# A Flamingo block of cross-attention and dense experts: host-transposed context, its split on GpSimd, and feed-forward work in blocks

**Profile.** The page is one execution under the profiler, slowest core; times in us unless marked ns, Lnnn a source line. Parts: engine busy times, 40 slices in busy tenths (PEclk is TensorE's granted clock), DMA queues, the critical chain, the costliest instruction groups (busy, mean ns, idle before and its releaser), DMA issues.

```text
span 1945.2 us, 33535 instructions
## 1 busy us (share of the span) xinstructions
PE 1868.9 (96%) x10552; PEld 1677.9 (86%) x10552; DVE 1401.7 (72%) x2290; ACT 846.9 (44%) x1613; POOL 1104.7 (57%) x839
## 2 busy tenths in 40 slices
PE   4999999999999978999999999998999999999998
PEld 4999999999999977888888888887888888888887
DVE  3677777777777666777776776779777677677767
ACT  3676766767676663332332332234223233233232
POOL 3233232323323266877777777779677777777753
PEclk8999999999999988999999999999999999999999
DMA  5002020110101021322112112112321211212211
GB/s 161 16 25 62 15 65 14 55 34 35 53 19 50 13 77 53 103 66 65 44 64 65 46 62 65 53 37 95 123 72 60 65 45 63 65 43 65 62 47 49
DMA packets 47483, 110.39 MB, mean 57 GB/s; under 512 B 12872, under 2 KB 12872, under 8 KB 47424
## 3 DMA queue, kind: packets, MB, share of 16 engines
q1 hardware_dynamic: 47424, 109.63, 18.0%
HBM read 98.61 MB, written 11.01 MB: 56 GB/s over the span
## 4 chain that ended last, share of the span: by engine, by line
PE 83%; DVE 5%; issue 5%; ACT 3%; POOL 2%; DMA 1%; SPq 0%; ACTq 0%; POOLq 0%; DVEq 0%
PE bank L681 31%; PE scores L656 28%; PE bank L534 14%; PE scores L599 3%; PE bank L622 3%; PE bank L609 3%; DVE queries L819 1%; ACT queries L1033 1%; POOL xres L1252 1%; DVE neg_max L838 1%; DVE probsT L768 1%; DMA ctx_raw<-in_ctx 1%; PE bank L541 1%; ACT probs L1060 0%; DMA w_raw<-in_L_xattn_Wq 0%
## 5 line engine op out<-in xcount | busy, mean ns | idle before, releaser
L681 PE MATMUL bank<-w2s,hs 128*128 128x512 f32 x2688 | 693.8, 394 | 5.8 <-issue 4.1
L656 PE MATMUL scores<-xs,w1s 128*128 128x448 f32 x2688 | 622.5, 367 | 0.1
L681 PEld LDWEIGHTS bank<-w2s,hs 128*128 128x128 f32 x2688 | 504.4, 188 | 101.5 <-issue 5.1
L656 PEld LDWEIGHTS scores<-xs,w1s 128*128 128x128 f32 x2688 | 508.1, 189 | 64.7 <-issue 0.4
L1150 ACT ACTIVATE h_full<-h_sum,b1T 128x448 f32<-128x448 f32 x256 | 171.8, 671 | 773.2 <-DVE h_sum L906 773.2
L925 DVE TENSOR_TENSOR acc<-bank,acc 128x512 f32<-128x512 f32 x434 | 298.8, 688 | 180.0 <-PE bank L681 178.7
L906 DVE TENSOR_TENSOR h_sum<-scores,h_sum 128x448 f32<-128x448 f32 x448 | 273.1, 621 | 127.9 <-PE scores L656 126.6
L768 DVE TENSOR_TENSOR hs<-h_full,hs 128x448 fp32r<-128x448 f32 x256 | 278.5, 1088 | 6.4 <-ACT hs L1151 5.2
L1218 POOL TENSOR_SCALAR probs<-probs,row_inv 112x750 f32<-112x750 f32 x64 | 140.9, 2202 | 243.4 <-DVE row_inv L844 243.4
L1288 POOL CAST w1s<-w_stage 128x768 fp32r<-128x768 f32 x64 | 53.5, 835 | 220.0 <-PE scores L656 219.9
L1151 ACT ACTIVATE hs<-h_sum,b1T 128x448 fp32r<-128x448 f32 x256 | 167.7, 655 | 0.0
(11 more groups left out here) (108 smaller groups left out, 2125.9 us busy)
## 6 DMA issues: line engine op xcount, KB each, us to landing
w_stage<-in_L_ffn_w SPq DMA_DIRECT2D x128, 512.0 KB, 3.5
ctx_raw<-in_ctx SPq DMA_DIRECT2D x48, 250.0 KB
xa<-in_x SPq DMA_DIRECT2D x16, 224.0 KB, 4.6
xres<-in_x SPq DMA_DIRECT2D x16, 224.0 KB, 2.7
x_scratch<-xres SPq DMA_DIRECT2D x16, 224.0 KB, 2.3
xt_scratch<-yT SPq DMA_DIRECT2D x16, 224.0 KB, 3.1
x_raw<-xt_scratch SPq DMA_DIRECT2D x4, 896.0 KB, 7.2
x_tile<-x_scratch SPq DMA_DIRECT2D x7, 256.0 KB, 2.8
```

Source lines behind the costliest of these rows:

```text
L656: mm = pe.matmul(mb[BANK_OF[name]][:, 0:TH], w1s[j % 2][:, s, W_OF[name], kc, :], xs[:, i, m, kc, :], start=n == 0, stop=n == 5)
L681: mm = pe.matmul(bank[:, :], hs[j % 2][:, s, ht, t * P:(t + 1) * P], w2s[j % 2][:, m, ht, :], start=n == 0, stop=n == 5)
```

**Old kernel.**

| | before |
|---|---|
| time, median of 3 | 1943.13 us (1940.43 to 1947.77) |
| the profiled execution's own time | 1947.09 us |
| its span | 1945.2 us, mean granted clock 0.987 |
| TensorE busy | 1868.9 us (96%) |
| VectorE busy | 1401.7 us (72%) |
| ScalarE busy | 846.9 us |
| GpSimd busy | 1104.7 us |

**Computes.**

```python
x = x + tanh(g_xattn) * xattn(layernorm(x), ctx)       # x (8, 224, 512), ctx (8, 750, 512), fp32
x = x + tanh(g_ffn) * ffn(layernorm(x))
# xattn: 8 heads of 64
q, k, v = x @ Wq, ctx @ Wk, ctx @ Wv
out = softmax(q @ k.T / 8) @ v @ Wo + bo
# ffn: 8 experts, every token goes through all of them; hidden width 1024
h = gelu(einsum('nd,edh->neh', xf, w1) + b1)
y = einsum('neh,ehd->ned', h, w2) + b2
out = (y * norm_g[:, None, None]).sum(axis=1)          # norm_g from an RMS-normed gate
```

**Change tried.** The host hands the context over transposed, in halves of 376 and 374 keys. For the later batches GpSimd rounds and subtracts it from SBUF, for batch 0 ScalarE and VectorE do. Items `C` thus leave TensorE and its banks. The weights come in eight pieces (items `N`), three of them split by ScalarE and VectorE and five by GpSimd, and the loads of the head are reordered. All three plans have new orders. In the feed-forward stage a step does its seven products and then the seven tiles of the step before; at the turn to the second half of the tokens the tiles come first. Results are written over the accumulators and stored from there, and three tiles instead of two are loaded ahead.

```diff
--- before.py
+++ after.py
-CR = 3
 SK = NK // 3
 HALVES = [(0, 376), (376, NK)]
+HK = 376
...
@@ -87,32 +89,35 @@
 
 
 HEAD_PLAN = plan("""
-    L0.0 L0.1 A0.0 A0.1 C0 C1 X0 C2 X1 C3 C4 K0.0.0 C5 K0.0.1 Q0.0 K0.1.0 S0.0 S0.1 V0.0 V0.1 K0.1.1 M0.0 M0.1
-    R0.0 R0.1 Q0.1 S1.0 V0.2 V0.3 S1.1 V0.4 V0.5
+    C0.0 N0 C0.1 L0.0 A0.0 L0.1 K0.0.0 N1 A0.1 K0.1.0 N2 X0 X1 C1.0 C1.1 Q0.0 K0.0.1 N3 N4 V0.0 N5 S0.0 S0.1 V0.1
+    Q0.1 S1.0 R0.0 R0.1 K0.1.1 V0.2 N6 M0.0 N7 M0.1 V0.3 V0.4 V0.5 S1.1
 """)
 
 
 BODY_PLAN = plan("""
-    D<7 K1.0.0 Q1.0 T0.0 K1.0.1 R1.0 R1.1 T0.1 T0.2 M1.0 M1.1 S2.0 S2.1 O<0 L<1.0 P0 D0 T1.0 A<1.0 R2.0 R2.1
-    K1.1.0 T1.1 T1.2 M2.0 M2.1 S3.0 S3.1 O<1 L<1.1 V1.0 Y<0 K1.1.1 V1.1 P1 D1 T2.0 A<1.1 R3.0 R3.1 V1.2 T2.1 T2.2
-    M3.0 M3.1 S4.0 S4.1 P2 D2 V1.3 T3.0 L>0.0 V1.4 Y<1 C>0 Q1.1 R4.0 R4.1 C>1 T3.1 T3.2 M4.0 M4.1 S5.0 S5.1 V1.5
-    P3 A>0.0 D3 T4.0 V>0.0 C>2 C>3 C>4 R5.0 R5.1 X>0 T4.1 L>0.1 T4.2 A>0.1 M5.0 M5.1 S6.0 S6.1 V>0.1 K>0.0.0 V>0.2
-    P4 D4 X>1 T5.0 C>5 R6.0 R6.1 T5.1 T5.2 M6.0 M6.1 S7.0 S7.1 P5 D5 K>0.0.1 T6.0 Q>0.0 R7.0 R7.1 K>0.1.0 T6.1
-    T6.2 M7.0 M7.1 S>0.0 S>0.1 V>0.3 K>0.1.1 P6 D6 T7.0 Q>0.1 R>0.0 R>0.1 V>0.4 V>0.5 T7.1 T7.2 M>0.0 M>0.1 S>1.0
-    S>1.1 P7
+    D<7 K1.0.0 T0.0 R1.0 Q1.0 R1.1 K1.1.0 T0.1 M1.0 T0.2 S2.0 O<0 M1.1 P0 S2.1 L<1.0 D0 R2.0 T1.0 R2.1 A<1.0 T1.1
+    K1.0.1 O<1 M2.0 S3.0 S3.1 L<1.1 T1.2 K1.1.1 A<1.1 V1.0 Y<0 V1.1 M2.1 D1 P1 R3.0 T2.0 R3.1 T2.1 T2.2 V1.2 M3.0
+    S4.0 S4.1 P2 D2 M3.1 R4.0 V1.3 T3.0 C>0.0 Y<1 L>0.0 R4.1 T3.1 T3.2 V1.4 C>0.1 Q1.1 M4.0 S5.0 S5.1 M4.1 A>0.0
+    P3 D3 V1.5 V>0.0 L>0.1 R5.0 R5.1 T4.0 T4.1 X>0 M5.0 T4.2 S6.0 A>0.1 M5.1 S6.1 R6.0 V>0.1 V>0.2 K>0.0.0 C>1.0
+    X>1 P4 D4 C>1.1 K>0.1.0 T5.0 T5.1 R6.1 M6.0 T5.2 S7.0 S7.1 M6.1 R7.0 P5 D5 K>0.0.1 T6.0 Q>0.0 T6.1 R7.1 M7.0
+    V>0.3 T6.2 S>0.0 S>0.1 M7.1 K>0.1.1 Q>0.1 D6 P6 T7.0 R>0.0 V>0.4 T7.1 T7.2 M>0.0 V>0.5 R>0.1 S>1.0 M>0.1 P7
+    S>1.1
 """)
 
 
 END_PLAN = plan("""
-    D<7 K1.0.0 T0.0 K1.0.1 R1.0 R1.1 T0.1 T0.2 M1.0 S2.0 S2.1 M1.1 O<0 L<1.0 D0 A<1.0 P0 T1.0 T1.1 R2.0 K1.1.0
-    T1.2 M2.0 S3.0 R2.1 Y<0 O<1 L<1.1 S3.1 K1.1.1 Q1.0 V1.0 M2.1 V1.1 P1 R3.0 A<1.1 T2.0 T2.1 R3.1 T2.2 M3.0 S4.0
-    D1 S4.1 R4.0 V1.2 V1.3 P2 M3.1 V1.4 D2 G0 T3.0 G1 R4.1 G2 M4.0 M4.1 V1.5 T3.1 T3.2 S5.0 S5.1 Y<1 Q1.1 U0 D3 P3
-    R5.0 Z M5.0 T4.0 T4.1 R5.1 T4.2 M5.1 G3 W0.0 U1 S6.0 S6.1 B0 U2 P4 W0.1 R6.0 D4 T5.0 T5.1 M6.0 W0.2 S7.0 T5.2
-    R6.1 R7.0 U3 M6.1 U4 P5 S7.1 D5 W0.3 T6.0 R7.1 T6.1 T6.2 M7.0 U5 M7.1 P6 D6 T7.0 T7.1 T7.2 W0.4 D7 P7 W1.0 H0
-    W1.1 U6 H1 H2 O0 L1.0 H3 O1 W1.2 L1.1 H4 A1.0 A1.1 H5 Y0 W1.3 Y1 W1.4 H6
+    R1.0 M1.0 D<7 R1.1 T0.0 K1.0.0 Q1.0 T0.1 K1.1.0 M1.1 K1.0.1 T0.2 S2.0 O<0 R2.0 S2.1 D0 R2.1 L<1.0 P0 T1.0 M2.0
+    T1.1 T1.2 M2.1 S3.0 S3.1 A<1.0 O<1 V1.0 P1 D1 L<1.1 V1.1 Z Y<0 T2.0 T2.1 A<1.1 S4.0 R3.0 R3.1 M3.0 V1.2 K1.1.1
+    M3.1 T2.2 S4.1 G0 P2 D2 Q1.1 V1.3 G1 V1.4 T3.0 T3.1 G2 R4.0 Y<1 M4.0 T3.2 S5.0 S5.1 M4.1 R4.1 G3 P3 W0.0 D3
+    V1.5 U0 R5.0 T4.0 T4.1 R5.1 U1 T4.2 S6.0 P4 B0 M5.0 M5.1 W0.1 W0.2 R6.0 S6.1 R6.1 T5.0 D4 T5.1 U2 T5.2 U3 M6.0
+    S7.0 S7.1 M6.1 W0.3 R7.0 D5 P5 T6.0 T6.1 R7.1 M7.0 U4 T6.2 W0.4 P6 U5 M7.1 U6 H0 T7.0 T7.1 D6 T7.2 H1 P7 D7 H2
+    H3 H4 O0 O1 W1.0 W1.1 W1.2 L1.0 L1.1 H5 A1.0 Y0 W1.3 A1.1 Y1 W1.4 H6
 """)
 
-SPLIT_AT = [("X", 0, 0), ("C", 0, 3)]
+
+WEIGHT_PIECES = [("wk", 0), ("wq", 0), ("wv", 0), ("wk", 1), ("wq", 1), ("wv", 1), ("wo", 0), ("wo", 1)]
+POOL_PIECES = (2, 4, 5, 6, 7)
+GW = G * DH
...
-            ctx_raw = a("ctx_raw", [P, CR, D])
+            ctx_raw = a("ctx_raw", [P, KC, HK])
             xnT = a("xnT", [P, 2, KC, NQ], F32R)
+            with ExitStack() as staging:
+                ctx_head = alloc(staging, "ctx_head", [P, KC, NK - HK])
             kst[1] = a("keys1", [P, G, NK], F32R)
             vst[1] = a("values1", [P, NKT, G // 2, 4, DH], F32R)
             qst[1] = a("queries1", [P, 2, G, NQ], F32R)
             wo = a("wo", [P, 2, KC, D], F32R)
 
             with ExitStack() as staging:
-                w_raw = alloc(staging, "w_raw", [P, 4, KC, D])
+                w_raw = alloc(staging, "w_raw", [P, len(WEIGHT_PIECES), KC, GW])
...
-            def load_ctx(b, t):
+            def load_ctx(b, half):
                 if isinstance(b, int) and b == 0:
-                    if t >= CR:
-                        sp.wait_ge(in_psum["C"], t + 1 - CR)
+                    dst = ctx_head if half else ctx_raw
                 else:
-                    sp.wait_ge(in_psum["C"], b * NKT + (t + 1 - CR))
+                    sp.wait_ge(lo_out["C"], b * KC + half * 2)
                     alone(sp, passed["sp"])
-                sp.dma_start(ctx_raw[0:KT, t % CR, :], ctx[b, t * KT:(t + 1) * KT, :]).then_inc(ctx_loaded[t % CR], 16)
-
-            def load_w(i, w):
-                sp.dma_start(w_raw[:, i], w.rearrange("(c p) n -> p c n", p=P)).then_inc(w_loaded[i], 16)
+                    dst = ctx_raw
+                k0, k1 = HALVES[half]
+                sp.dma_start(dst[:, :, 0:k1 - k0], ctx[b, :, :, k0:k1]).then_inc(ctx_loaded[half], 16)
+
+            def load_w(i):
+                name, g = WEIGHT_PIECES[i]
+                w = {"wk": Wk, "wq": Wq, "wv": Wv, "wo": Wo}[name]
+                sp.dma_start(w_raw[:, i], w.rearrange("(c p) n -> p c n", p=P)[:, :, g * GW:(g + 1) * GW]
+                             ).then_inc(w_loaded[i], 16)
...
+            load_w(0)
+            load_ctx(0, 0)
+            for qt in range(2):
+                load_x(0, qt)
+            load_w(1)
+            load_ctx(0, 1)
+            for i in range(2, len(WEIGHT_PIECES)):
+                load_w(i)
             sp.dma_start(tanh_g[:, 0:1], g_xattn.partition_broadcast(P)).then_inc(g_loaded, 16)
             sp.dma_start(tanh_g[:, 1:2], g_ffn.partition_broadcast(P)).then_inc(g_loaded, 16)
-            load_ctx(0, 0)
-            load_ctx(0, 1)
-            for qt in range(2):
-                load_x(0, qt)
-            load_w(0, Wk)
-            for t in range(2, NKT):
-                load_ctx(0, t)
-            load_w(1, Wq)
-            load_w(2, Wv)
-            load_w(3, Wo)
...
-                    for t in range(CR):
-                        load_ctx(b + 1, t)
+                    load_ctx(b + 1, 0)
                 if name == "first":
-                    sp.wait_ge(w_lo, 2)
-                    sp.wait_ge(pool_w_lo, 2)
+                    sp.wait_ge(pool_w_lo, len(POOL_PIECES))
...
-                if kind == "C":
-                    t = item[2]
-                    pe.wait_ge(ctx_loaded[t % CR], (b + db) * (16 * NKT // CR) + 16 * (t // CR + 1))
-                    last = transposes(bank, ctx_raw[:, t % CR, :], KT, P)
-                elif kind == "X":
+                if kind == "X":
                     pe.wait_ge(ln_out, n_ln(0, b + db, item[2]))
                     last = transposes(bank, xa[:, item[2], :], QT, P)
                 elif kind == "Y":
@@ -568,11 +567,14 @@
                 elif kind == "K":
                     _, _, g, p, half = item
                     k0, k1 = HALVES[half]
-                    pe.wait_ge(lo_out["C"], number(("C", db, (k1 - 1) // KT), b))
                     cols = slice((2 * g + p) * P, (2 * g + p + 1) * P)
                     keys = slice(k0, k1)
-                    last = three(bank[:, 0:k1 - k0], [([wk[:, s, c, cols] for s in range(2)],
-                                                    [ctxT[:, s, c, keys] for s in range(2)]) for c in range(KC)])
+                    for c in range(KC):
+
+                        pe.wait_ge(lo_out["C"], number(("C", db, half, c // 2), b))
+                        last = three(bank[:, 0:k1 - k0], [([wk[:, s, c, cols] for s in range(2)],
+                                                           [ctxT[:, s, c, keys] for s in range(2)])],
+                                     first=c == 0, last=c == KC - 1)
...
             def step(g):
                 p, e, j = g
                 before = previous(g)
+                if at(g, TURN):
+                    for t in range(PT):
+                        second(before, t)
                 for i in range(NM):
                     product(g, i)
-                    second(before, i)
                     if isinstance(e, int) and e == NE - 1 and j == 1 and i in (0, 2, 4):
                         gate(p, i // 2)
+                if not at(g, TURN):
+                    for t in range(PT):
+                        second(before, t)
...
+                if kind == "N":
+                    if item[2] not in POOL_PIECES:
+                        split_w(item[2])
+                    return
+                if kind == "C":
+                    if db:
+                        return
+                    _, _, half, pair = item
+                    c = slice(2 * pair, 2 * pair + 2)
+                    k0, k1 = HALVES[half]
+                    src = ctx_head if half and not db else ctx_raw
+                    dve.wait_ge(hi_out["C"], number(item, b))
```

(162 more changed lines are left out.)

73 lines of the change are left out of this document (29 added, 44 removed).

**Outcome.** Faster: a run takes 2.2% less time than it did.

| | before | after |
|---|---|---|
| time, median | 1942.24 us (1940.43 to 1947.77, 4 runs) | 1899.75 us (1899.35 to 1901.04, 4 runs) |
| ratio | | 0.9778, 95% interval 0.9757 to 0.9798 |
| span of the profiled execution | 1945.2 us | 1899.3 us |
| TensorE busy, matmuls | 1868.9 us, 10552 | 1830.2 us, 10360 |
| VectorE / ScalarE / GpSimd busy | 1401.7 / 846.9 / 1104.7 us | 1321.5 / 814.4 / 1183.0 us |

What follows compares the result with a forecast made beforehand. TensorE was taken to bound the kernel nearly everywhere, idling mainly in the head and last batch. Savings of 18 + 3 + 15 + 8 + 1 = 45 us gave a forecast of 1898 us, range 1874 to 1922 us.

Steps and rivals of the forecast that it cites:

- the five terms: Whole kernel: context off TensorE 18, bank waits 3, head 15, last batch 8, turn 1 us, together 45 us less.
- the work taken from TensorE: Later batches: six context blocks leave TensorE, four transposes taking 0.43 us, so 2.6 us a batch, 18 us over seven.
- the head: Start of the kernel: keys start some 10 us earlier, the rest follows the loads without transposes; 15 us less.
- The waits for banks: Attention batches: short waits of the context transposes for their banks go too, about 3 us less.
- the last batch: Last attention batch: TensorE works 14.00 of 20 us at clock 0.59; a new order gives back about 8 us.
- the turn: Between the two feed-forward passes: the new order gives back little, 1 us.
- the steady feed-forward steps: Feed-forward stage: first-layer products wait 0.1 us in all 2688 matmuls, so blocks of products and tiles cannot shorten it.
- GpSimd has room for the context: Later batches: GpSimd takes four items of 752 columns, 2.7 us each, about 11 us a batch, which it has free.
- The stated way to the other side: GpSimd's 28 items precede its probability scaling, each holding TensorE up 2.7 us: 75 us more against 45 less, 1973 us.
- VectorE had slack enough not to lengthen the stage: Feed-forward stage: VectorE has slack enough that blocks of products and output tiles do not lengthen it.

**Why the prediction was right, and where its steps missed.**

The forecast was 1898 us (1874 to 1922), and the kernel took 1899.75 us. The time came out within 2 us, and that is luck in part: of the five terms two held (the work taken from TensorE and, more loosely, the head), and the misses of the others cancelled. The waits for banks, the last batch and the turn were forecast as 3 + 8 + 1 = 12 us and gave about 8 + 1 - 4 = 5 us; the steady feed-forward steps, forecast at nothing, gave 10.5 us.

**The main cause.** The kernel is 42.5 us faster above all because each attention batch takes 82.1 us instead of 85.7: TensorE no longer transposes the context, and the plan is ordered so that TensorE has other products to do while GpSimd works on the context. From the first key product of the first body to that of the last plan this gave 26.1 us. Both halves are needed. With 24 transposes a batch given back to TensorE the changed kernel took 1919.5 us, 19.75 us more, and 84.7 us a batch. With the old order of the body (and two key items exchanged in the head and in the last plan) it took 1937.3 us, 37.5 us more, and 87.1 us a batch, which is longer than the 85.7 us of the kernel before. Of these 87.1 - 82.1 = 5.0 us, 2.2 us are a wait for GpSimd once a batch, 1.1 us other waits, and 1.7 us the same work at a granted clock of 0.98 in the mean instead of 1.00. Which move within the new order removes which of them was not tested. The head gave 12.1 us more, and the feed-forward stage 6.7 us between the profiled executions (5.5 us with that part alone, by medians).

**The work taken from TensorE**, forecast as 18 us from 0.43 us for four transposes, held: putting them back cost 19.75 us, of which 17.9 us lie in the seven bodies, 2.5 us a batch. The 3 us for waits at their banks were too few: TensorE's idle time fell from 2.9 to 1.8 us a batch, about 8 us over seven, and of the old idle time 0.9 us a batch stood directly before context transposes. So the two terms, 21 us together, measured 26.1. Whether the new order had a share in that idle time was not separated. The reasoning took the new order to be harmless rather than necessary, and that was its thin place.

**GpSimd has room for the context** was right in size: an item took 0.81 + 1.65 us against 2.7 forecast. The stated way to the other side, context items ahead of the scaling of the probabilities, is real, but smaller than priced: in the old order TensorE waited 2.2 us once a batch for the probabilities from GpSimd, not 2.7 us for each of four items. The other side that the forecast named was 1973 us; the slowest kernel with the old order, which also had two key items of the body exchanged, took 1948.7 us. The new order lets the queue of GpSimd be just as full (scaling starts at 410.66 us, right behind a context item) and gives TensorE other products meanwhile. The Trainium skill, "GPSIMD Engine Reference", section "Engine selection", gives GpSimd roughly the line rate with one input and about twice the time of VectorE with two. The trace agrees: on GpSimd the cast of 752 columns took 0.81 us, against 0.83 us on ScalarE, and the subtraction 1.65 us, against 0.94 us on VectorE, 1.8 times as long.

**The head**, forecast as 15 us, gave 12.1. The first key product came 11.2 us earlier (12.27 instead of 23.50 us) and the first scores 10.8 us (33.47 instead of 44.28 us). The order of the loads is a small part of it: with the loads in the old order the kernel took 1902.6 us, 2.9 us more, and its head about 1 us more. In the kernel before, TensorE waited 13.9 us for context loads ahead of its transposes and 6.9 us for a split context item; both waits are gone. How the gain divides between the transposes that left TensorE and the weights in pieces was not tested. After the first keys the splitting holds the head back: VectorE's subtraction of 1024 columns took 1.23 us alone and 3.29 us beside one of GpSimd, and TensorE then waited 4.2 us for work that VectorE did behind it. The Trainium skill names this in the "GPSIMD Engine Reference", section "Specifications": GpSimd shares its SBUF interfaces with VectorE and contends with its instructions that have two SBUF inputs. This subtraction is one, and the trace agrees: 3.29 against 1.23 us.

**The last batch**, forecast as 8 us, gave 1.0, and even that is within the spread: the last plan in its old order took 103.4 us in one execution and 100.3 us in another (of the kernel with the feed-forward part alone), in its new order 102.4 us. This step failed. It took idle time and a low clock for something that a new order removes. Waits of TensorE in the last plan, before and after:

```profile
PE bank L622 <- DVE probsT L768: 6.4, 3, 2.7
PE bank L609 <- POOL probs L1218: 5.6, 2, 3.7
PE bank L541 <- DVE xa L764: 4.7, 2, 3.2
```

```profile
PE bank L624 <- DVE probsT L777: 10.2, 7, 3.3
PE bank L544 <- DVE xa L773: 6.8, 2, 6.6
...
PE bank L611 <- POOL probs L1244: 2.5, 2, 2.1
```

In all, TensorE waited 23.0 us before (600 to 765 us) and 23.7 us after (563 to 727 us). Of the waits for GpSimd 3.1 us are gone. The waits for VectorE's split probabilities grew from 6.4 to 10.2 us and those for the normalised x from 4.7 to 6.8 us. The wait moved from one engine to another, and the mean granted clock rose only from 0.89 to 0.91.

**The steady feed-forward steps**, forecast as not to be shortened because TensorE waits 0.1 us in 2688 products there, were. This step failed as well: a stretch in which TensorE never waits still became faster. Seven products and seven tiles take 18.15 or 18.34 us when they alternate and 18.05 us in blocks. There are 27 such steps in each of the two passes, and the kernel before had one pass of each length: 27 x 0.10 + 27 x 0.29 = 10.5 us between the two profiled executions. With the feed-forward part alone every steady step took 18.05 us and the kernel 1936.6 against 1942.1 us. The gain lies in the spacing of the matmuls: a block of 42 matmuls of 512 columns takes 9.53 us, 227 ns each (833.51 - 823.98 us), an alternating group of six took 1.38 us, 230 ns each (1023.21 - 1021.83 us). The idle column cannot show it. By the starts of the single matmuls the loss follows the change of kind: in the first pass of the kernel before, the six matmuls of a tile took 236, 228, 232, 231, 227 and 227 ns from start to start (means of some 70 tiles between 1020 and 1200 us). In a block too the first few are slower, 230, 232, 230 and 228 ns, but that comes once in a step and not seven times. In the second pass, with the longer step, a tile's spacing does not settle at all (235, 233, 236, 224, 231 and 236 ns), and the products are slower as well, 204 instead of 202 to 203 ns. Why the spacing grows after a change, and why the alternating order has two lengths of a step, is not settled: no run here separates the change of kind from what the other engines do at that moment.

**The turn and the end**, forecast as 1 us less at the turn between the two passes, cost about 4 us. This step failed too. From the last expert's second step to the second pass's third the new order spends 15.1 us beyond its steady steps (105.38 - 5 x 18.05) where the old one, one step longer, spent 12.7 (121.56 - 6 x 18.15); the end of the second pass costs some 1.5 us more. In both passes TensorE now waits 1.5 and 1.0 us for VectorE's additions in the step in which VectorE also works on the gate; before, it waited there 0 us for them. That VectorE had slack enough not to lengthen the stage was right for the steady steps and wrong for these.

**What to carry to other kernels.**

Work moved off the busiest engine pays only if the order of the plan moves with it: the same removal came to 3.6 us less a batch with the new order and to 1.4 us more with the old one (in the slowest of that kernel's nine runs). So a change of place and a change of order are to be tried together and measured apart. An engine that is never idle can still gain from the order of its instructions; compare the period of a steady step between two kernels, not only the waits. A low clock and idle time in a stretch full of dependences are not a reserve until one can name which wait goes away and which comes next.

**What the runs showed of the hardware that was not expected.**

The alternating order of products and tiles runs at two speeds. At a granted clock of 1.00 and with TensorE busy in 100.00 of 100.00 us, a step took 18.15 us in one pass and 18.34 us in the other pass of the same execution, and 18.34 us in both passes of another kernel. The four runs of that kernel (the changed one with products and tiles alternating) lay at 1902.55, 1907.12, 1908.44 and 1913.02 us, which would fit three levels 27 x 0.19 = 5.1 us apart. The changed kernel, in blocks, lay between 1899.35 and 1901.04 us. That the levels come from this is inferred; only the profiled executions show their steps. It is not the only source of such a difference: two executions with the same attention code, of the kernel before and of the one with the feed-forward part alone, reached the last product of step 0 at 761.09 and 756.77 us, 4.3 us apart before the first steady step.

In blocks GpSimd's subtraction for the first-layer weights took 2131 and 2136 ns, in the alternating order 1842 and 1862 ns, though its code is the same.

VectorE's subtractions with both inputs in SBUF took 1.23 us for 1024 columns with GpSimd idle, and 3.29 us beside a subtraction of GpSimd, 2.7 times as long.
